# A context load moved ahead of the expert stage's work, and a new order of the first cross attention's opening

### What is the reference?

```python
def cross(x, ctx):                # both layers; the first also has biases bq, bk, bv, bo
    q, k, v = norm(x) @ Wq + bq, ctx @ Wk + bk, ctx @ Wv + bv
    s = einsum("bhqd,bhkd->bhqk", heads(q), heads(k)) / sqrt(8)
    return x + merge(softmax(s) @ heads(v)) @ Wo + bo
...
x = cross(x, ctx)                 # x0
x = x + self_attention(norm(x))   # a0
x = x + experts_top1(norm(x))     # f0: 7 experts and a shared one
x = cross(x, ctx)                 # x1, other weights
x = x + rope_attention(norm(x))   # a1
x = x + experts_top2(norm(x))     # f1: 9 experts
```

### What was edited?

The two loads of the second cross attention are handed to the expert stage one by one: SyncE issues the first at the begin of the block, ahead of its wait for the scatters, and the second where both were. GpSimd still splits after its last scatter: weights, the first high part, then a wait for the scatters to land, the first low part, and the second context. In the first opening the first high part goes from ScalarE to GpSimd; GpSimd makes the second low part between the second and the third piece of the first tile's queries; ScalarE waits for its weights after the first normalised row; the bias goes into x in four pieces, each behind a piece of the queries, in place of one addition behind the first two maxima.

```diff
--- before.py
+++ after.py
@@ -198,18 +198,16 @@
 
 
 
-    def pool_work(pool):
+    def pool_work(pool, scattered):
         split_weights(nc, pool, s, B, W)
-        for t in range(2):
-            wait(pool, s["ctx_split"], 2 * t)
-            split_high(nc, pool, s, B, t, t)
-            split_low(nc, pool, s, B, t, t)
-
-    def loads(sp):
-        for t in range(2):
-            load_context(sp, s, B, W, t)
-
-    return pool_work, loads
+        split_high(nc, pool, s, B, 0, 0)
+        scattered(pool)
+        split_low(nc, pool, s, B, 0, 0)
+        pool.wait_ge(s["ctx_split"], 2)
+        split_high(nc, pool, s, B, 1, 1)
+        split_low(nc, pool, s, B, 1, 1)
+
+    return pool_work, [lambda sp, t=t: load_context(sp, s, B, W, t) for t in range(2)]
 
 
 def cross_attention(nc, cx, norms, name, X, XNT, con, W, s, B, loads, opening=None):
@@ -298,16 +296,19 @@
                 nc.gpsimd.memset(VB[0][:, :, :, :, :], 0.0).then_inc(opening.zeroed, 1)
                 pool.wait_ge(opening.zeroed, 2)
                 split_weights(nc, pool, s, B, W)
+                split_high(nc, pool, s, B, 0, 0)
                 split_low(nc, pool, s, B, 0, 0)
                 pool.wait_ge(s["ctx_split"], 2)
                 split_high(nc, pool, s, B, 1, 1)
-                split_low(nc, pool, s, B, 1, 1)
-                pool.wait_ge(s["ctx_split"], 4)
+                pool.wait_ge(s["ctx_split"], 3)
                 opening.wait_constants(pool)
             pool.wait_ge(s["q_ready"], 1)
             for b in range(BT):
                 wait(pool, s["qbd_ready"], b)
                 if b == 2:
+                    if opening:
+                        split_low(nc, pool, s, B, 1, 1)
+                        pool.wait_ge(s["ctx_split"], 4)
                     spread_values(0, 0, 0)
                     pool.wait_ge(s["v_pool"], 1)
                 queries(0, 0, b)
@@ -413,14 +414,13 @@
                 act.wait_ge(opening.zeroed, 1)
                 nc.scalar.copy(VB[1][:, :, :, :, :].rearrange("p k j g d -> p (k j g d)"),
                                zero[:, :].broadcast_to([P, BT * KB * J * G * DH])).then_inc(opening.vb_zeroed, 1)
-                act.wait_ge(s["ctx_loaded"], 32)
-                nc.scalar.copy(ctx_hl[0][:, :, :], B.ctx_raw[:, :, :]).then_inc(s["ctx_split"], 1)
-                W["wait"](act)
             nc.scalar.activation(table[:, 0:1], zero[:, :], ACT.Sqrt)
             act.wait_ge(norms.square_ready, stage + 1)
             nc.scalar.activation(rstd[:, :], rvar[:, :], ACT.Sqrt).then_inc(norms.rstd_ready, 1)
             act.wait_ge(norms.shift_ready, stage + 1)
             normalised_row(0)
+            if opening:
+                W["wait"](act)
             value_copies(0, 0, 0)
             normalised_row(1)
             turned_rows(0)
@@ -494,9 +494,9 @@
                     nc.vector.tensor_scalar(QT[:, group(c)], pj[c % 2][:, :], SCALE, None,
                                             ALU.mult).then_inc(s["q_ready"], 1)
             if biased:
-                add_bias = lambda: nc.vector.tensor_tensor(
-                    X[:, :, :], X[:, :, :], bo[:, :].unsqueeze(1).broadcast_to([P, T, D]),
-                    ALU.add).then_inc(s["xb_ready"], 1)
+                add_bias = lambda c: nc.vector.tensor_tensor(
+                    X[:, NB * c:NB * c + NB, :], X[:, NB * c:NB * c + NB, :],
+                    bo[:, :].unsqueeze(1).broadcast_to([P, NB, D]), ALU.add).then_inc(s["xb_ready"], 1)
 
             def values(t, h):
 
@@ -521,7 +521,7 @@
             def update(t, p):
                 dve.wait_ge(s["out_mm"], t + 1)
                 if biased:
-                    dve.wait_ge(s["xb_ready"], 1)
+                    dve.wait_ge(s["xb_ready"], NG)
                 row = X[:, ds(t, 1), :].rearrange("p o d -> p (o d)")
                 nc.vector.tensor_tensor(row, xo[p], row, ALU.add).then_inc(s["x_updated"], 1)
 
@@ -530,6 +530,9 @@
                 W["wait"](dve)
             for c in range(NG):
                 queries(c)
+                if biased:
+                    dve.wait_ge(norms.xn_act, stage * NG + c + 1)
+                    add_bias(c)
 
             def maximum(n, q, h):
                 dve.wait_ge(s["pair_scored"], 2 * n + h + 1)
@@ -562,9 +565,6 @@
                     maximum(n, b % 2, 1)
                     if b == 0 and first:
                         values(0, 1)
-                        if biased:
-                            dve.wait_ge(norms.xn_act, (stage + 1) * NG)
-                            add_bias()
                     turn(n, b % 2, 0)
                     if b == 1 and not first:
                         finish(t - 1, 1 - p)
@@ -1309,10 +1309,12 @@
                     pool.indirect_dma_start(outbox, bass.IndirectOffsetOnAxis(R.target[:, t - AHEAD:t - AHEAD + 1], 0),
                                             rows[:, t - AHEAD, :], None).then_inc(s["scattered"], 16)
             if next_pool:
-                next_pool(pool)
+                next_pool(pool, lambda eng: eng.wait_ge(s["scattered"], since["scattered"] + 16 * NT))
 
         @block.sync
         def _(sp):
+            if next_loads:
+                next_loads[0](sp)
             sp.wait_ge(s["scattered"], since["scattered"] + 16 * NT)
             for n in range(T // 4):
                 for c in range(choices):
@@ -1320,7 +1322,7 @@
                     sp.dma_start(back[c][:, 4 * n:4 * n + 4, :],
                                  outbox[at:at + 4 * P, :].rearrange("(t p) d -> p t d", p=P)).then_inc(returned[n], 16)
             if next_loads:
-                next_loads(sp)
+                next_loads[1](sp)
             if store:
                 for n in range(T // 4):
                     sp.wait_ge(s["x_done"], since["x_done"] + n + 1)
```

### What does the profiler show before the change?

The page is one execution under the profiler, slowest core; times in us unless marked ns, Lnnn a source line. Parts: engine busy times, 40 slices in busy tenths (PEclk is TensorE's granted clock), DMA queues, the critical chain, the costliest instruction groups (busy, mean ns, idle before and its releaser), DMA issues. The chain is left out here.

```text
span 1083.9 us, 40065 instructions
## 1 busy us (share of the span) xinstructions
PE 903.8 (83%) x14496; PEld 773.5 (71%) x14497; DVE 760.7 (70%) x1761; ACT 649.1 (60%) x2044; POOL 629.3 (58%) x707
## 2 busy tenths in 40 slices
PE   4999999999689999878795599989989976369982
PEld 3777877877578888763795488878878744359872
DVE  5878888787677777745454488887887877656544
ACT  6898888888534443343332588888888832224332
POOL 6888888888212222204774488888888700037772
PEclk9999999999899999968898699999999978569997
DMA  7111110110400000010123501101101000111124
GB/s 236 37 43 24 35 39 21 38 39 2 164 14 2 0 0 0 1 39 1 42 51 93 215 24 41 40 20 39 39 20 39 3 1 2 40 25 48 48 49 140
DMA packets 24808, 47.53 MB, mean 44 GB/s; under 512 B 5088, under 2 KB 16736, under 8 KB 24096
## 3 DMA queue, kind: packets, MB, share of 16 engines
q1 hardware_dynamic: 20768, 38.43, 11.8%
q0 software_dynamic: 3968, 8.13, 2.9%
HBM read 39.34 MB, written 7.21 MB: 43 GB/s over the span
## 5 line engine op out<-in xcount | busy, mean ns | idle before, releaser
L448 ACT ACTIVATE x_probs<-x_sc,x_nmax 128x257 f32<-128x257 f32 x512 | 236.0, 474 | 62.5 <-DVE x_nmax L538 58.4
L633 PE MATMUL x_sc<-x_kt,x_qbd 128*128 128x257 f32 x1024 | 251.0, 388 | 6.2 <-ACT x_probs L448 2.8
L546 DVE STREAM_TRANSPOSE x_probsT<-x_probs 128x512 f32<-128x512 f32 x256 | 179.5, 701 | 78.4 <-ACT x_probs L448 74.9
L633 PEld LDWEIGHTS x_sc<-x_kt,x_qbd 128*128 128x128 f32 x1024 | 178.3, 190 | 41.4 <-ACT x_probs L448 11.6
L538 DVE TENSOR_REDUCE x_nmax<-x_sc 128x2 f32<-128x514 f32 x256 | 164.9, 673 | 20.7 <-PE x_sc L633 19.7
L291 POOL TENSOR_TENSOR x_qbd<-x_qt,consts 128x512 f32<-128x512 f32 x128 | 134.1, 1048 | 34.1 <-DVE x_qt L494 11.8
L1304 POOL DMA_INDIRECT f_rows<-inbox,source x62 | 63.5, 1025 | 109.4 <-POOLq L1038 87.3
L619 PE MATMUL x_pj<-cross_ctx_hl,cross_whi 128*128 128x258 f32 x256 | 82.0, 341 | 52.8 <-POOL cross_ctx_hl L184 28.1
L398 ACT COPY cross_vb<-x_vs 32x512 f32<-32x512 f32 x192 | 117.3, 611 | 3.1
L652 PE MATMUL x_oacc<-x_probsT,cross_vb 128*32 128x32 f32 x8192 | 97.9, 199 | 11.0 <-DVE x_probsT L546 10.0
L448 ACT ACTIVATION_READ_ACCUMULATOR x_probs<-x_sc,x_nmax 128x1 f32 x512 | 104.1, 203 | 0.0
(11 more groups left out here) (249 smaller groups left out, 1791.7 us busy)
## 6 DMA issues: line engine op xcount, KB each, us to landing
cross_ctx_raw<-in_ctx SPq DMA_DIRECT2D x64, 258.0 KB, 3.8
w<-in_f_w SPq DMA_DIRECT2D x1, 3456.0 KB, 12.8
w<-in_f_w SPq DMA_DIRECT2D x1, 3072.0 KB, 10.4
inbox<-rows SPq DMA_DIRECT2D x2, 1024.0 KB, 5.7
rows<-f_outbox SPq DMA_DIRECT2D x8, 256.0 KB, 4.5
w<-in_f_w SPq DMA_DIRECT2D x1, 1728.0 KB, 16.3
w<-in_f_w SPq DMA_DIRECT2D x1, 1536.0 KB, 13.7
x<-in_x SPq DMA_DIRECT2D x2, 512.0 KB, 4.8
```

Source lines behind the costliest of these rows:

```text
L448: nc.scalar.activation(probs[q][:, j, :], sc[j // 2][:, j % 2, 0:KV], ACT.Exp, bias=nmax[q][:, j:j + 1], accum_out=sums[q][:, j:j + 1]).th ...
L546: nc.vector.transpose(probsT[q][:, 2 * h:2 * h + 2, :], probs[q][:, 2 * h:2 * h + 2, 0:256]).then_inc(s["p_transposed"], 1)
L633: last = nc.tensor.matmul(sc[j // 2][:, j % 2, 0:KV], qbd[p][:, b, G * j:G * (j + 1), :], KT[p][:, b, 0:KV], start=True, stop=True)
```

### What were the times without the change?

| what | value |
|---|---|
| median of 3 runs (lowest to highest) | 1087.55 us (1086.43 to 1087.77) |
| the profiled execution: its time, its span | 1085.93 us, 1083.9 us |
| busy share of the span: TensorE, VectorE, ScalarE, GpSimd | 83%, 70%, 60%, 58% |
| TensorE busy in 577 to 601 us | 7.27 of 24 us |
| TensorE busy in 31 to 60 us | 27.93 of 29 us |
| one context, from issue to landing (median of 64 issues) | 3.8 us |

### Faster or slower?

Run time stayed within half a per cent, down by 0.41%.

| kernel | median us | runs (lowest to highest) | ratio to before (95% interval) |
|---|---|---|---|
| before | 1087.49 | 10 (1083.89 to 1090.25) | |
| changed | 1082.72 | 10 (1081.11 to 1084.77) | 0.9959 (0.9944 to 0.9973) |

What follows compares the result with a forecast made beforehand. The prediction took one GpSimd chain (load, split, load, split) to bound the kernel at the seam before the second cross attention. Its sum was 1087.55 − 9.5 + 1.3 − 1.0 = about 1078.3 us, range 1075 to 1082.

Steps and rivals of the forecast that it cites:

- The seam, forecast −9.5 us: Between expert stage and second cross attention: moving the first load under the expert loop takes 9.5 us off the path.
- The chain that was laid out: GpSimd at the seam: from 577.6 us, splits 2.0 and 2.4, second load 4.7, splits 1.9 and 2.4, ending about 591.2.
- The cost in the expert stage, forecast +1.3 us: Expert stage: the early 516 KB load shares the DMA engines with the first row gathers, adding an estimated 1.3 us.
- The opening, forecast −1.0 us: First opening: two gains, less later projections and a delayed first maximum that eats most of it, leave 1 us gained.
- a start of the projections 0.9 us later: First opening: the high split moves from ScalarE (1.05 us) to GpSimd (1.9 us), so projections start about 0.9 us later.
- the delay of the first maximum by the bias pieces: First opening: four bias pieces delay VectorE's query copies and so the first maximum, eating most of the gain; no separate size.
- The first gain: First opening: the second low split, 2.36 us, no longer stands ahead of GpSimd's first queries.
- The second gain: First opening: the 2.80 us bias addition leaves the path between the first maxima and the first transposition.

### Why was the prediction right at the seam and wrong in the opening?

The main cause of the outcome is the early load: it takes a 9.25 us wait for the first context out of the seam in front of the second cross attention. Alone, with the opening left as it was, it brought the kernel from 1086.73 to 1078.26 us (ratio 0.9929, 0.9916 to 0.9942). The changed kernel reached 1082.72 us from 1087.49 (0.9959), because its new opening takes part of that back: alone it made the kernel slower, 1088.52 us (ratio 1.0019, 1.001 to 1.0028), where the prediction counted on 1 us of gain. In the profiled executions, from the kernel before to the changed one, the opening lost 3.07 us by the first gather, the expert stage 1.40, the seam gained 9.34, and the rest lost 0.57, together 4.3 us less.

- **The seam, forecast −9.5 us: right.** From the last scatter's issue to the first projection of the second cross attention 29.75 us became 20.41, a gain of 9.34. The chain that was laid out (split, load of 4.7 us, split) is what the trace shows, ending at 595.8 us; its terms as the forecast gave them add up to 591.0 us and not to 591.2, which changes nothing. VectorE, which the forecast left at 590.3 us, ended at 597.27: the scatters landed later, and its last two additions of returned rows, now beside GpSimd's splits, took 2.30 and 1.95 us (0.67 and 1.49 in the kernel before). It cost nothing: in all eight traces the next stage's first projection came 4.1 us behind the end of GpSimd's last split, whether VectorE had ended some 10 us before that or 1.5 us after it.
- **The cost in the expert stage, forecast +1.3 us: right in place and size.** The load of 516 KB shares the DMA engines with the first row gathers; the third waits 1.86 us for a landing where it waited 0.57. From first gather to last scatter the stage takes 59.82 us in place of 58.42, and 59.95 with the early load alone. The delay isn't caught up, since GpSimd's gathers and scatters then follow each other with 0.30 us between them up to the last one.
- **The opening, forecast −1.0 us: this is the step that failed.** It came out at +2.63 us where the values are first weighted (31.36 to 33.99 us). The prediction set two gains against a start of the projections 0.9 us later (it came so: 14.12 in place of 13.21) and against the delay of the first maximum by the bias pieces, which it took to be smaller than the gains. It was larger, and a slower clock, which the sum left out, came on top.
- **The first gain was real, but the pieces cost more.** GpSimd's second low split no longer stands in front of the queries that GpSimd lays out for the scores. With the bias in one piece this brought the first scores forward by 1.37 us (21.94 in place of 23.31) and the first maximum by 1.38 (23.11 in place of 24.49). With the pieces the first scores stayed at 23.25, behind TensorE's last query projection, and VectorE, busy with the pieces, came to the first maximum only at 26.72.
- **The second gain was next to nothing.** With the 2.80 us bias addition gone from in front of it the first transposition did begin earlier (28.55 in place of 29.82). But the weighting that uses it stands on TensorE behind the next scores as well, and in the kernel before these ended at 31.43 us and the transpositions at 31.11.
- **From the first maximum one chain carries the delay to the weighting.** The next scores wait for ScalarE: first exponential 27.44 in place of 26.46, key copies 29.25 in place of 28.26, scores 30.66 in place of 29.53. That is 1.13 of the 2.63 us; the other 1.50 are the scores' own length.
- **What delays that chain is mainly the bias in four pieces in front of the first maxima.** With the bias put back in one piece behind them, and all else as changed, the first maximum began at 23.11 in place of 26.72 us, 3.61 us earlier, and the first weighting at 31.52 in place of 33.99, 2.47 of the 2.63 us; the kernel took 1079.78 us. With the pieces alone on the old opening the first weighting came at 33.66 in place of 31.42 us. Putting only the high split back on ScalarE gave 0.67 us there (33.32).
- **The pieces were costed too low for two reasons.** They are work in front of the maxima that stood behind them (0.73, 0.68 and 0.84 us for the first three); and the piece that starts while GpSimd's low split is running is held up by it. The fourth took 2.20 us and ended at 26.80, 0.55 us after the low split's end at 26.25; on the old opening it was the second, 1.94 us, and again 0.55 us after the split's end (22.56 to 23.11). The Trainium skill says in "SBUF — State Buffer", section "SBUF: two separate sides", that VectorE and GpSimd share a port pair as an exclusive lock: of a GpSimd operation that reads SBUF and a VectorE operation with two SBUF inputs, whichever starts first has the pair for the whole instruction, and the other waits. The trace agrees: both held pieces read nearly as if they began when the split ended, and the two long additions at the seam ended 0.55 and 0.56 us after a split's end. The piece that came first was not held: with the pieces on the old opening the first began at 19.65 us, 0.10 us ahead of the low split, and took 0.68 us, while the split took 2.81 in place of 2.36. VectorE's twelve normalised rows took 5.20 us beside the first low split on GpSimd, and 3.15 us in the kernel before, where that split had ended.
- **The clock was left out of the sum.** The second scores took 3.40 us in place of 1.90, at a granted clock of 0.57 (30 to 34 us) in place of 1.00. This is 1.5 of the 2.63 us, but it isn't settled what brings it on. The clock fell also with the bias back in one piece (scores of 3.05 us), with the pieces alone (3.05 us) and with the high split back on ScalarE (3.51 us), and in no kernel with the whole old opening.

What stays open. Up to the second cross attention the halves of the change add within 0.03 us (the early load alone came there 7.59 us earlier than the kernel before, the new opening alone 2.69 later, both together 4.87 earlier). Behind it, in code that none of these kernels changes, the profiled executions took between 477.6 us (early load alone) and 480.0 us (bias in one piece), 479.1 in the kernel before, and the trace of the changed kernel shows no reason. Timed differences of 1 to 2 us carry that. So do the 1079.53 us of the kernel with the high split back on ScalarE: it began the second cross attention at 599.54 us, 0.38 us before the changed kernel, and its time lies 3.2 us below that kernel's (2.3 us below it when the changed kernel was run again, 1081.79 us). The split between the bias pieces and the high split therefore rests on the traces of the opening, not on the times. Nor is it explained why the first query copy came at 19.71 us with the pieces and at 18.65 with the bias in one piece, though the pieces stand behind it in the program. What it waits for is TensorE's first query projection: two matmuls that took 1.91 or 1.92 us in all five traces with the pieces and 1.02 to 1.27 us in the three without. The granted clock reads 1.00 from 17 to 20 us in all of them, so what slows them is not shown; of the 3.61 us by which the pieces delay the first maximum, 1.06 lie ahead of the first piece.

### What carries over to other kernels?

A load whose data isn't needed until a later stage can be issued under an earlier one whenever its buffer is free: what it gains is the wait read at the seam (9.25 us here), and what it costs is read in the waits of the transfers that it then meets (1.4 us here). Work moved to fill an engine's idle time must be followed to the next thing which that engine has to do on the critical chain: here VectorE's idle time lay in front of the first maxima, and filling it delayed them, while the operation that was freed had ended before the scores that its reader also waits for (31.11 and 31.43 us). Two changes that come together are best timed apart: one of these was worth 8.5 us alone and the other cost about 2.

### What was not expected of the hardware?

- One VectorE addition of 128x512 took 0.68 us where it began 0.10 us ahead of a GpSimd subtraction of 64x1032, and 2.20 us where such a subtraction had begun 1.05 us before it, so that the price of a piece depends on where GpSimd's work happens to fall.
- A change of a few microseconds in the order of the opening was enough for the granted clock to fall to 0.57 in 30 to 34 us, which made eight score matmuls 1.5 us longer.
